# Transposing x1 by DMA instead of by TensorE, with the steps at attention's end and the slabs around it rearranged

**Profiler page.** One profiled execution on the slowest core, in us unless ns is written; L12 is line 12 of the kernel. 1 busy time (PEld: TensorE's weight loads), 2 busy tenths in 40 slices (PEclk: granted clock), 3 DMA queues, 4 the chain that ended last, 5 costly groups with the idle time before them and its releaser, 6 DMA issues.

```text
span 1845.8 us, 22569 instructions; the slowest of 8 cores (1841.6 to 1845.8 us)
## 1 busy us (share of the span) xinstructions
PE 1810.8 (98%) x8544; PEld 823.3 (45%) x8544; DVE 682.1 (37%) x777; ACT 551.7 (30%) x553; POOL 142.9 (8%) x252
## 2 busy tenths in 40 slices
PE   5999999999999999999999999999999999999998
PEld 2444444444444444434444444444444444444444
DVE  1156666666666766778630000000000030120315
ACT  1155555554555555673422111111110000000001
POOL 2010000000000010010000000000000000000011
PEclk9999999999999999999999999999999999999999
DMA  9935332423153224354546545544545485444675
GB/s 156 140 64 100 58 61 46 92 49 63 47 97 63 52 35 63 58 84 145 195 122 116 77 73 79 79 72 78 80 72 77 69 153 96 92 95 86 136 148 177
DMA packets 54392, 168.28 MB, mean 91 GB/s; under 512 B 6416, under 2 KB 6416, under 8 KB 51984
## 3 DMA queue, kind: packets, MB, share of 16 engines
q0 software_dynamic: 29952, 109.07, 38.4%
q1 hardware_dynamic: 23184, 55.69, 9.9%
q10 hardware_dynamic: 1152, 2.10, 0.3%
HBM read 248.61 MB, written 27.26 MB: 149 GB/s over the span
## 4 chain that ended last, share of the span: by engine, by line
PE 95%; DMA 3%; DVE 1%; ACT 0%; issue 0%; POOL 0%; DVEq 0%; another core or an unknown queue 0%; ACTq 0%; POOLq 0%; SPq 0%
PE ps L782 23%; PE ps L753 22%; PE ps L428 12%; PE ps L436 12%; PE ps L432 6%; PE ps L582 6%; PE ps L629 6%; PE ps L710 4%; DMA W<-wvc 2%; PE ps L602 1%; PE ps L727 1%; PE ps L592 1%; DMA bo_bc<-x_scr 1%; DMA W<-p1t 1%; PE ps L673 0%; PE ps L798 0%
## 5 line engine op out<-in xcount | busy, mean ns | idle before, releaser
L753 PE MATMUL ps<-X,W 128*128 128x512 bf16 x1920 | 414.6, 379 | 0.0
L782 PE MATMUL ps<-W,H 128*128 128x512 bf16 x1904 | 412.2, 379 | 1.1 <-DVE X L1112 1.1
L870 ACT ACTIVATE X<-ps,neg_b 128x1024 bf16<-128x1024 f32 x256 | 285.0, 1115 | 271.7 <-PE ps L629 259.1
L1037 DVE TENSOR_TENSOR X<-X 128x1024 f32<-128x1024 f32 x224 | 274.5, 1226 | 194.9 <-ACT X L870 183.4
L753 PEld LDWEIGHTS ps<-X,W 128*128 128x128 bf16 x1920 | 187.8, 98 | 226.6
L782 PEld LDWEIGHTS ps<-W,H 128*128 128x128 bf16 x1904 | 186.3, 98 | 225.9 <-issue 1.5
L1112 DVE TENSOR_TENSOR X<-ps,bo_bc 128x512 f32<-128x512 f32 x24 | 16.4, 685 | 668.7 <-PE ps L782 668.3
L436 PE MATMUL ps<-W,H 128*128 128x512 bf16 x1024 | 251.8, 381 | 7.2 <-DMA W<-wvc 7.2
L926 ACT ACTIVATE H<-ps,b_sb 128x1024 bf16<-128x1024 f32 x64 | 71.4, 1116 | 353.2 <-PE ps L753 347.4
L436 PEld LDWEIGHTS ps<-W,H 128*128 128x128 bf16 x1024 | 99.2, 99 | 127.2 <-issue 14.3
L582 PE MATMUL ps<-X,H 128*128 128x512 bf16 x512 | 152.9, 380 | 2.5 <-ACT X L846 1.2
(11 more groups left out here) (112 smaller groups left out, 1011.1 us busy)
## 6 DMA issues: line engine op xcount, KB each, us to landing
W<-p1t POOLq DMA_DIRECT2D x64, 512.0 KB, 6.0
W<-p2n POOLq DMA_DIRECT2D x60, 512.0 KB, 7.6
H<-xtc POOLq DMA_DIRECT2D x16, 512.0 KB, 45.8
W<-wvc POOLq DMA_DIRECT2D x16, 512.0 KB, 12.1
W<-wqt POOLq DMA_DIRECT2D x16, 512.0 KB, 7.2
xpieces<-xn SPq DMA_DIRECT2D x32, 256.0 KB, 3.8
xbo_scr<-xpieces SPq DMA_DIRECT2D x32, 256.0 KB, 4.7
H<-xbo_scr SPq DMA_DIRECT2D x8, 1024.0 KB, 6.0
```

Of the source, the lines that this page charges most:

```text
L753: ins = t.matmul(bank[b0 + c], wslab[ring(ho)][:, half(i, 128)], X[:, i * 1024 + c * 512:i * 1024 + (c + 1) * 512], start=(i == 0), stop=( ...
L782: ins = t.matmul(bank[s], hid[k][:, half(s, 128)], w[:, half(i, 512)], start=(k == 0), stop=(k == (31 if p == 3 and s == 7 else 63)))
L870: a.activation(out=pbuf[n % 3], in_=pair[turn(h, tc) % 2], func=AF.Exp, bias=neg_b[:, h:h + 1]).then_inc(a_exp, 1)
L1037: v.tensor_add(acc, acc, pbuf[n % 3]).then_inc(d_acc, 1)
```

**Starting point.**

| what | value |
|---|---|
| time, median of 3 runs | 1847.05 us (1846.99 to 1847.8) |
| profiled execution, its own time | 1847.35 us |
| its span, slowest core (core 3) | 1845.8 us |
| spans of the 8 cores | 1841.6 to 1845.8 us |
| granted TensorE clock | 0.997 to 0.999 |
| TensorE matmul busy | 1810.8 us, 98% |
| VectorE / ScalarE / GpSimd busy | 682.1 / 551.7 / 142.9 us |

**Reference program.**

```python
# x: (4, 2048, 2048), 16 heads of 128, float32
q = (x @ Wq.T + bq).reshape(b, s, h, dh) * cos(rot)
k = (x @ Wk.T + bk).reshape(b, s, h, dh) * sin(rot)
v = (x @ Wv.T + bv).reshape(b, s, h, dh)
scores = einsum('bshd,bthd->bhst', q, k) / sqrt(dh) * spiral_weight[head]
out = einsum('bhst,bthd->bshd', softmax(scores), v).reshape(b, s, d)
x1 = layernorm(x + out @ Wo.T + bo)
h = gelu(x1 @ proj1.T + proj1_bias)          # 8192 wide
x2 = layernorm(x1 + h @ proj2.T + proj2_bias)
```

**Modification.** x1's transposes leave TensorE: a DMA transpose on SyncE's queue writes X directly, and the identity, the copies of ScalarE and their banks' waits go. Of the first four slabs of the first FFN product, slabs 2 and 3 get places of their own and are loaded after attention; the ring starts with slab 4, once the last transpose has landed. Q's norm sums use four groups of 32 columns, each over 256 values, in place of two of 64 over 512. At attention's end the squares, the norm step of head 14 and the fills of the output projection sit at other steps. Wo's slabs 8 to 13 lie over the second half of x^T, which is free once K is done. The second bias is added block by block for the blocks 4 to 7 of the first three passes.

```diff
-    return n % NRING
+    return n if n < 2 else (n - 2) % NRING
 
 
 def ring_full(n):
-    return 16 * (n // NRING + 1)
+    return 16 if n < 2 else 16 * ((n - 2) // NRING + 1)
...
-    return 12 if h < 13 else 13 if h == 13 else 11
+    return 13 if h == 13 else 12
...
+                 + wslab[2:6] + [H[:, 16384 + i * 2048:18432 + i * 2048] for i in range(6)]
+                 + [H[:, 12288 + i * 2048:14336 + i * 2048] for i in range(2)])
+        xb = [H[:, i * 4096:(i + 1) * 4096].bitcast(F32) for i in range(3)]
         x1bf = [H[:, 40960 + i * 2048:40960 + (i + 1) * 2048] for i in range(2)]
+        p1_own = [H[:, 45056 + i * 2048:47104 + i * 2048] for i in range(2)]
...
+            x1t = X[:].rearrange("p (i c) -> p i c", c=1024)
             for s in range(8):
+                e.wait_ge(d_x1bf, s + 1)
+                e.dma_start_transpose(x1t[:, :, half(s, 128)], x1bf[s % 2]).then_inc(s_xt[s], 16)
...
                 if h == 14:
                     e.wait_ge(pe_k, 64)
-                    e.wait_ge(pe_q, 32)
-                    for d in range(8, 12):
+                    for d in range(8, 14):
                         load(wo_sb[d], won[d], s_wo[d])
-            for d in range(12, 16):
+            e.wait_ge(pe_q, 32)
+            for d in range(14, 16):
                 load(wo_sb[d], won[d], s_wo[d])
 
             def slab(n, src):
@@ -399,11 +398,18 @@
 
             for n in range(2):
                 slab(n, p1t[n])
+            e.wait_ge(pe_av, 256)
+            for i in range(2):
+                load(p1_own[i], p1t[2 + i], s_own[i])
             e.wait_ge(pe_wo, 32)
-            for n in range(2, 6):
-                slab(n, p1t[n])
-            for n in range(6, 64):
-                e.wait_ge(pe_f1, n - 5)
+
+            e.wait_ge(s_xt[7], 16)
+            for n in range(4, 64):
+
+                if 8 <= n < 10:
+                    e.wait_ge(pe_f1, n - 7)
+                elif n >= 10:
+                    e.wait_ge(pe_f1, n - 5)
...
+                for c in range(4):
+                    ins = t.matmul(dst[32 * c:32 * c + 32, 512:768],
+                                   ones_sq_sb[:, 0:32], sq_q[:, half(c, 256)],
...
+            def wo_fill(d):
+                wo_ready(d)
+                for c in (2, 3):
+                    wo_mm(1, d, c)
...
+                    if h == 15 and tc == 2:
+                        wo_fill(9)
...
-                    if (h == 14 and tc >= 11) or (h == 15 and 2 <= tc < 11):
-                        if h == 14:
-                            t.wait_ge(a_q, 32)
-                        d = tc - 11 if h == 14 else tc + 3
-                        wo_ready(d)
-                        for c in (2, 3):
-                            wo_mm(1, d, c)
+                    if h == 14 and tc >= 10:
+                        t.wait_ge(a_q, 32)
+                        wo_fill(tc - 10)
+                    if h == 15 and tc == 0:
+                        wo_fill(6)
+                    if h == 15 and tc == 1:
+                        wo_fill(7)
+                        wo_fill(8)
+                    if h == 15 and 3 <= tc <= 6:
+                        wo_fill(tc + 7)
...
-            def transposes(s):
-                t.wait_ge(d_x1bf, s + 1)
-                for k in range(2):
-                    dst = bank[TR_BANKS[s][k]].bitcast(BF16)
-                    for i in range(8):
-                        c = (k * 8 + i) * 128
-                        ins = t.transpose(dst[:, i * 128:(i + 1) * 128],
-                                          x1bf[s % 2][:, c:c + 128], ident_sb[:])
-                    ins.then_inc(pe_tr, 1)
...
-                    if s == 2 and c == 3:
-                        t.wait_ge(d_r1, 8)
-                        transposes(0)
-                    if s == 3 and c == 1:
-                        t.wait_ge(d_r1, 10)
-                        transposes(1)
-                    if s == 3 and c == 3:
-                        transposes(2)
-                    if s >= 4 and c == 2:
-                        transposes(s - 1)
-
-            def f1(ho, c, b):
-                for i in range(16):
-                    ins = t.matmul(bank[b], wslab[ring(ho)][:, half(i, 128)],
-                                   X[:, i * 1024 + c * 512:i * 1024 + (c + 1) * 512],
-                                   start=(i == 0), stop=(i == 15))
-                return ins
-
-
-            for ho in range(4):
-                t.wait_ge(s_w[ho], ring_full(ho))
-                if ho == 0:
-                    t.wait_ge(a_xt, 8)
-                if ho == 1:
-                    t.wait_ge(a_xt, 14)
-                if ho == 2:
-                    t.wait_ge(d_r1, 29)
-                if ho == 3:
-                    transposes(7)
-                f1(ho, 0, 2 * ho)
-            t.wait_ge(a_xt, 16)
-            for ho in range(4):
-                f1(ho, 1, 2 * ho + 1).then_inc(pe_f1, 1)
+
+            p1_first = [wslab[0], wslab[1]] + p1_own
+            for c in range(2):
+                for ho in range(4):
+                    if c == 0:
+                        if ho < 2:
+                            t.wait_ge(s_w[ho], 16)
+                        else:
+                            t.wait_ge(s_own[ho - 2], 16)
+                    if ho == 0:
+                        for s in range(4 * c, 4 * c + 4):
+                            t.wait_ge(s_xt[s], 16)
+
+                    t.wait_ge(d_r1, 25 + 2 * ho + c)
+                    for i in range(16):
+                        ins = t.matmul(bank[2 * ho + c], p1_first[ho][:, half(i, 128)],
+                                       X[:, i * 1024 + c * 512:i * 1024 + (c + 1) * 512],
+                                       start=(i == 0), stop=(i == 15))
+                    if c == 1:
+                        ins.then_inc(pe_f1, 1)
...
-                        if tc == norm_step(h) - 5:
+                        if tc == (7, 6, 4)[max(h - 12, 0)]:
                             k_square(h + 1, 0)
-                        if tc == norm_step(h) - 4:
+                        if tc == (8, 8, 6)[max(h - 12, 0)]:
                             k_square(h + 1, 1)
-                        if h != 13 and tc == (10 if h < 13 else 9):
+                        if h < 13 and tc == 10:
                             q_square(h + 1, 0, 2)
-                        if h == 13 and tc in (10, 11):
-                            q_square(14, tc - 10, tc - 9)
+                        if (h == 13 and tc == 10) or (h == 14 and tc == 8):
+                            q_square(h + 1, 0, 1)
+                        if (h == 13 and tc == 11) or (h == 14 and tc == 10):
+                            q_square(h + 1, 1, 2)
...
-            def xt_copy(s):
-                for k in range(2):
-                    a.wait_ge(pe_tr, 2 * s + k + 1)
-                    a.activation(
-                        out=X[:, k * 8192:(k + 1) * 8192].rearrange(
-                            "p (i c) -> p i c", c=1024)[:, :, half(s, 128)],
-                        in_=bank[TR_BANKS[s][k]].bitcast(BF16).rearrange(
-                            "p (i c) -> p i c", c=128),
-                        func=AF.Copy).then_inc(a_xt, 1)
...
-                    v.wait_ge(pe_tr, 2 * (s - 1))
+                    v.wait_ge(s_xt[s - 2], 16)
...
-                    if s % 4 == 0:
+
+                    if s == 0 or (p == 3 and s == 4):
                         for k in range(4):
                             add_b2(n + k)
+                        v.drain()
+                    elif s >= 4 and p < 3:
+                        add_b2(n)
                         v.drain()
                     if p == 3 and s == 5:
```

More of the change, by code:

```diff
@@ L4 @@
 import numpy as np
-import ml_dtypes
 import concourse.bass as bass
@@ L15 @@
 AX = mybir.AxisListType
-BF = ml_dtypes.bfloat16
 PI = math.pi
@@ L69, in norm_step @@
 def norm_step(h):
-    return 12 if h < 13 else 13 if h == 13 else 11
+    return 13 if h == 13 else 12
 def turn(h, tc):
     return 18 * h - (h > 0) + tc + (h > 0 and tc > 2) + (h < 15 and tc > norm_step(h))
-TR_BANKS = [(6, 7), (0, 1), (2, 3), (6, 7), (2, 3), (6, 7), (2, 3), (1, 3)]
 def build():
@@ L97, in build @@
     b1b = nc.dram_tensor("b1b", [128, 64], F32, kind="ExternalInput").ap()
-    consts = nc.dram_tensor("consts", [128, 72], F32, kind="ExternalInput").ap()
-    ident = nc.dram_tensor("ident", [128, 128], BF16, kind="ExternalInput").ap()
+    consts = nc.dram_tensor("consts", [128, 68], F32, kind="ExternalInput").ap()
     xbo_scr = nc.dram_tensor("xbo_scr", [1024, 2048], F32, kind="Internal").ap()
@@ L115, in build @@
         H = sbuf("H", [128, 65536], BF16, is_transpose_dest=True)
-        X = sbuf("X", [128, 16384], BF16)
+        X = sbuf("X", [128, 16384], BF16, is_transpose_dest=True)
         W = sbuf("W", [128, NRING * 2048], BF16)
@@ L124, in build @@
         bo_bc = sbuf("bo_bc", [128, 2048], F32)
-        ident_sb = sbuf("ident_sb", [128, 128], BF16)
```

(68 more changed lines are left out.)

**Outcome.** The kernel now needs 0.66% less time.

The changed kernel took 1835.49 us, the median of its runs, against 1847.22 us for the kernel before in the same series: 11.7 us less, a ratio of 0.9934 with a 95% interval of 0.992 to 0.9948. The forecast was 1833.5 us, 1829.5 to 1841. The profiled execution took 1834.92 us, with a span of 1833.2 us on its slowest core, and 1830.0 to 1833.2 us over the cores.

The account below looks back on a forecast made before the run. TensorE, busy for 98% of the span, was taken to bound the kernel. The terms summed to 14.1 us less, with nothing to 3 us lost to the last DMA transpose: 1833.5 us, range 1829.5 to 1841.

Parts of the forecast that it names:

- Transposes: TensorE's stream: the 128 transposes go, eight blocks of 16 at 0.89 us each, 7.1 us less.
- The price of a DMA transpose: After the output projection: guessed 5 to 12 us for 512 KB against about 9.4 us free, so nothing to 3 us lost.
- each earlier one: DMA transposes of the blocks before the last: 13.8 us each to land, so they should hide.
- Q's norm sums: Four products of 256 columns in four groups, estimated 0.05 us each, 3.2 us in all, so 3.2 us less.
- The wait before the last norm sums: Last head's norm sums, made in head 14: the 2.2 us wait for ScalarE's squares covered by earlier squares and fill matmuls.
- the fills that move: Last head: the other fills move between steps that ScalarE or VectorE paces, counted as nothing.
- The held slabs: First FFN product: slabs held beforehand should end a 0.5 us wait.
- The second bias: Second bias added by tiles: should end VectorE's 1.1 us wait.

**Why the prediction was right, and which terms were off.**

The main cause of the gain is TensorE work taken out of a stream without gaps. The kernel was 11.7 us faster (1847.22 to 1835.49 us). Of that the transposes are the largest part: eight blocks of 16 held TensorE for 0.89 us each, and with them alone put back in the changed kernel every core's stream was 7.14 us longer and the kernel took 1842.28 us, beside 1848.29 us for the kernel before in the same series.

**Transposes, forecast 7.1 us.** Right: 7.14 us. In the trace of before a block that starts at 961.94 us is followed by the next product at 962.83 us, and the forecast took that distance eight times.

**The price of a DMA transpose, guessed at 5 to 12 us with up to 3 us lost.** The guess was the weak step, as no row of before had a DMA transpose. The loss is nothing. On the slowest core the eight took 4.3 to 10.0 us to land (median 7.3), and the last, which has the least time, let GpSimd go on 4.8 us after its issue. The forecast found 9.4 us free for it (9.3 us in the trace), and it used about half. How much it would use also hung on something that the forecast did not look at, what moves beside it: with slabs 2 and 3 loaded when the output projection ends, and not beforehand, it took 7.3 to 9.2 us, and 1.2 to 2.1 us were left. That each earlier one has a whole row block of 13.8 us was also right.

**Q's norm sums, forecast 3.2 us.** Right in size: with the two groups alone put back, 14 heads took 0.23 us more each, 3.18 us, and the last two 0.06 us together. The way there was not exact. The forecast put the whole gain on Q's products, from 0.40 us to 0.20 us a head, by sharing out busy times. The starts show 0.34 us to 0.21 us for Q's products and 0.33 us to 0.23 us for K's, which had not been changed; and it counted 16 heads where 14 count. That the two slips cancel is luck. The Trainium skill, TensorEngine Tiling (Array Packing), section Key Properties, says that tiles can load weights and multiply in parallel. The rows agree: four products of 512 columns into four groups hold the stream for 0.33 us in the kernel before, where four products of the full width take 0.86 us (32 of them from 940.90 to 947.81 us in the changed kernel, 0.216 us each).

**The wait before the last norm sums, forecast 2.2 us.** The earlier squares, and fills put before the sums, were to cover it whole. Mis-sized: from the norm sums in head 13 to row block 2 the stream gained 1.34 to 1.68 us (median 1.35), and the old steps put back alone cost 1.56 us. The wait of 2.2 us did go, and so did one of 1.2 us in head 15. But ScalarE, with an exp of 1.12 us in each step, and VectorE, with a sum of 1.23 us, pace the steps at attention's end, so a fill put earlier is probably missing later; that is read from the waits that stand there now and was not tried by itself. On core 0, the slowest of the changed kernel, TensorE's waits on these two engines (and the unexplained ones around them) add up to 6.9 us before (3.0 before the norm sums, 1.2 and 1.1 before scores, 0.7 for nsel, 0.5 before the denominator, 0.4 for nprod) and to 5.5 us after (0.8 and 0.3 before the norm sums, 1.7 and 0.3 before scores, 0.8 for nsel, 0.8 for nprod, 0.8 before a fill), 1.4 us less; each sum holds 0.6 us from outside the stretch. The forecast took the whole of one wait off and counted the fills that move as nothing, because ScalarE or VectorE paces those steps; it did not ask which waits that pace would put in the place of the one that goes.

**The held slabs, forecast 0.5 us.** Right as a mechanism, but it was one core's number. Over the cores the wait was 0 to 1.7 us (the first four slabs gained 0.89 to 2.58 us, of which 0.89 us is the last transposes' block). With the two slabs loaded late again, the cores lost 0 to 1.2 us.

**The second bias, forecast 1.1 us.** Mis-sized: seven of the eight cores had no such wait in the trace of before. The timeline of core 3 of the kernel before shows how it arose there:

```profile
1499.13 0.32 SPq L320 DMA_DIRECT2D bo_bc<-x_scr  x1
...
1503.85 0.69 DVE L1085 TENSOR_TENSOR bo_bc<-bo_bc,b_bc 128x512 f32<-128x512 f32 x1 [4.00 <-DMA bo_bc<-x_scr]
...
1505.17 0.69 DVE L1085 TENSOR_TENSOR bo_bc<-bo_bc,b_bc 128x512 f32<-128x512 f32 x1 [0.63 <-DMA bo_bc<-x_scr]
...
1506.63 0.69 DVE L1085 TENSOR_TENSOR bo_bc<-bo_bc,b_bc 128x512 f32<-128x512 f32 x1 [0.76 <-DMA bo_bc<-x_scr]
1511.45 0.69 DVE L1085 TENSOR_TENSOR bo_bc<-bo_bc,b_bc 128x512 f32<-128x512 f32 x1 [4.13 <-DMA bo_bc<-x_scr]
1512.29 0.69 DVE L1112 TENSOR_TENSOR X<-ps,bo_bc 128x512 f32<-128x512 f32 x1
...
1513.12 3.18 PE L782 MATMUL ps<-W,H 128*128 128x512 bf16 x14 [1.05 <-DVE X L1112]
```

VectorE added the bias to four tiles before it emptied the first of their banks. The load of the fourth tile, issued at 1499.13, came only at 1511.45, 12.3 us later. So a bank that needed the first tile alone was emptied at 1512.98, and TensorE, which wanted it, stood still for 1.05 us. Tile by tile this chain cannot form through the fourth load; in the changed kernel no core shows it. That the new order is what removed it was not tried, and with one core in eight it may as well be the load's luck. It was worth little on the slowest core's time either way: without it core 3's span would have been about 1844.7 us, and core 4's, at 1845.2 us, the longest.

**Sum.** By the medians of the stages the change is worth 3.2 us (Q's sums) + 1.35 us (attention's end) + 7.14 us (transposes) + 0.56 us (slab waits), 12.2 us. The measured difference was 11.7 us by the medians of all runs, and 12.2 us by the three runs of the changed kernel that lie within 1.1 us of each other. The forecast's 14.1 us was too large by the wait at attention's end (0.85 us) and the bias (1.1 us), and it had taken half a microsecond back for the transpose, which cost nothing. Agreement closer than this would mean little, since the start alone differs more from one execution to the next (the first norm sums come 1.6 us earlier to 2.3 us later by the core).

**What to carry to other kernels.**

Where TensorE has no gaps, every instruction that another unit can do is worth its own length in the stream, and that length is read from the distance of starts around it; what it costs elsewhere is one question, whether the last one lands inside the work that does not need it, beside all that moves at that time (here 4.8 us with no slab loads beside it, up to 9.2 us with two). Order the work so that the first products use only what is long there (here 13.8 us of columns 0 to 511). Take a wait off the sum only after looking at all cores, since one seen on one core can be that core's luck, and after asking which engine paces the stretch, since there a wait that goes leaves others behind.

**What the runs showed of the hardware.**

- A DMA transpose of 128x2048 bfloat16 (512 KB) between two places in SBUF, issued from SyncE, took 4.3 us at least to land and 7.3 us at the median on the slowest core (10.0 us at most), while the stores of 1 MB on the same queue landed in 4.9 us at the median. Its issue kept SyncE's queue busy for 1.8 to 7.9 us. The Trainium skill, Advanced Engine Details and Errata, section X-Bar Transpose (TRN2), holds that such transposes are as fast as ordinary DMAs. In this trace half the bytes mostly took longer, so it does not bear that out; but they shared the DMA and went to another memory than the stores, and no run compared the two alone.
- Loads beside a DMA transpose made it slower. The last one landed 4.3 to 4.4 us after its issue on all eight cores of the changed kernel, and 6.8 to 8.7 us after it where two slabs of 512 KB had been issued 3.8 us ahead.
- Four unchanged products into groups of 32 columns stood 0.33 us before the next ones when these were two of 512 columns in groups of 64, and 0.21 to 0.23 us when these were four of 256 columns in groups of 32. So the form of the next products counts in what a packed group costs; whether by the width of their groups or by their columns was not tried, and why is open.
- The small packets of the transposes (some 2,060 each) took nothing measurable from TensorE. In row blocks 2 to 7, where seven of the eight DMA transposes ran, the stream with the transposes back on TensorE was longer by 6.25 us on every core, which is seven times their own 0.89 us and nothing besides.
